# Layer-0 field copies two steps ahead of use, and the rearrangement of a batch a slot sooner

### What does this kernel compute?

```python
e = jnp.stack([tbl_0[ids[:, 0]], ..., tbl_38[ids[:, 38]]], axis=1)   # (2048, 39, 16), fp32
x0 = xk = e
direct = []
for idx, (W, b) in enumerate([(w0, b0), (w1, b1), (w2, b2)]):        # 128 outputs each
    z = jax.nn.relu(jnp.einsum('bhd,bkd,hks->bsd', x0, xk, W) + b[None, :, None])
    if idx != 2:
        xk = z[:, :64, :]
        direct.append(z[:, 64:, :])
    else:
        direct.append(z)
z = jnp.sum(jnp.concatenate(direct, axis=1), axis=-1)                # (2048, 256)
h = jnp.concatenate([z, dense_ctx], axis=1)                          # (2048, 272)
h = jnp.maximum(h @ W_top1 + b_top1, 0.0)
h = jnp.maximum(h @ W_top2 + b_top2, 0.0)
y = h @ W_top3
```

### Which lines change?

ScalarE's copy of the layer-0 fields of the next slot (`copy_x0`) moves from step 4 to step 9. From batch 2 on, the transposes of a batch move ten and nine steps up, its write to `scratch` stands before the tile loads of the third slot of the batch before, and its rearrangement behind them, no longer in the fourth slot. The lookups' steps follow the transposes. The first slot's `x_rot` and `x_rep` are read from `scratch`, over two queues, and the semaphore of the copies is split in four. The steps of the dense top move, and the program gets 11 more steps at its end.

```diff
--- before.py
+++ after.py
@@ -36,7 +36,7 @@
 
 HIDDEN_AT = {0: LAST[0] + 3, 1: LAST[1] + 2, 2: None}
 DIRECT_AT = {0: LAST[0] + 4, 1: LAST[1] + 2, 2: LAST[2] + 3}
-XR0_AT = LAST[0] + 2
+XR0_AT = STEPS - 2
 ADD_AT = {"01": LAST[1] + 4, "2": LAST[2] + 4}
 
 
@@ -45,10 +45,9 @@
 X_REST = F0 * D - 128 * (X_BLOCKS - 1)
 X_WRITES = 4
 COPIES = 8
-X_AT = (-2 * STEPS + 7, -2 * STEPS + 9)
-TOP_AT = (5 * STEPS + 2, 5 * STEPS + 5, 5 * STEPS + 8, 6 * STEPS + 1, 6 * STEPS + 4)
+TOP_AT = (5 * STEPS + 2, 5 * STEPS + 5, 6 * STEPS + 3, 6 * STEPS + 6, 6 * STEPS + 9)
 SIDE_LAG = 2
-END = SLOTS * STEPS + 3 * STEPS
+END = SLOTS * STEPS + 4 * STEPS
 
 SPLIT = {n: [first + nf + i for layer, first, nf, np_ in sorted(CHUNKS) if layer == n for i in range(np_)]
          for n in range(3)}
@@ -98,7 +97,14 @@
     return sum(has_chunk(s) for s in range(t + 1) if s % STEPS in LAST.values()) - 1
 
 
-SIDES = sorted([(4 * STEPS * n + at, "x", n, i) for n in range(BT) for i, at in enumerate(X_AT) if n > 0]
+
+def x_steps(n):
+
+    first = 4 * STEPS * n - 2 * STEPS
+    return (first + 7, first + 10) if n == 1 else (first - 3, first)
+
+
+SIDES = sorted([(at, "x", n, i) for n in range(1, BT) for i, at in enumerate(x_steps(n))]
                + [(4 * STEPS * n + at, "top", n, i) for n in range(BT) for i, at in enumerate(TOP_AT)])
 SIDE_OF = {s[0]: (place + 3, *s[1:]) for place, s in enumerate(SIDES)}
 assert len(SIDE_OF) == len(SIDES)
@@ -111,8 +117,7 @@
 
 
 def lookup_steps(n):
-    begin, end = 4 * STEPS * n + X_AT[1] - 4 * STEPS + 5, 4 * STEPS * n + X_AT[0] - 3
-    begin = max(begin, 2)
+    begin, end = x_steps(n - 1)[1] + 4 if n > 1 else 2, x_steps(n)[0] - 4
     return [begin + f * (end - begin) // F0 for f in range(F0)]
 
 
@@ -195,7 +200,7 @@
         low_weights = sem("low_weights")
         x_out = sem("x_out")
         rows_out = sem("rows_out")
-        copies_out = sem("copies_out")
+        copies_out = [sem(f"copies_out{q}") for q in range(DQ)]
         rep_in = sem("rep_in")
         rot_in = sem("rot_in")
         x_in = [[sem(f"x_in{b}{c}") for c in range(4)] for b in range(2)]
@@ -216,6 +221,15 @@
 
         block = ctx.enter_context(nc.Block())
 
+        def first_rot(queue, tiles):
+
+            queue.wait_ge(x_out, 16 * X_WRITES)
+            rows = scratch[0]
+            for t in tiles:
+                windows = bass.AP(tensor=rows.tensor, offset=rows.offset + t * D * 128,
+                                  ap=[[D * 128, F0], [T0 * D * 128, 3], [1, C]])
+                queue.dma_start(x_rot[0:3 * F0, t], windows).then_inc(rot_in, 16)
+
         def x_tiles(g, c):
             return x[:, g % 2, 5 * c:5 * c + 5]
 
@@ -231,28 +245,33 @@
                 sp.dma_start(twice, x_t[:, 0:2]).then_inc(x_out, 16)
                 sp.dma_start(to[F0 * D + 256:X_ROWS * D], x_t[0:(X_ROWS - F0) * D - 256, 2]).then_inc(x_out, 16)
 
-            def copy_rows(n):
+            def by_block(n):
+                return scratch[n].rearrange("(r q e) s -> r q (e s)", q=DQ, e=DQ)
+
+            def order_rows(n):
                 sp.wait_ge(x_out, (n + 1) * 16 * X_WRITES)
-                rows = scratch[n].rearrange("(r q e) s -> r q (e s)", q=DQ, e=DQ)
-                sp.dma_start(rows_dram[n].rearrange("q r c -> r q c"), rows).then_inc(rows_out, 16)
-                for q in range(DQ):
-                    for a in range(2):
-                        half = rows[a * T12:(a + 1) * T12, q].unsqueeze(0).to_broadcast([COPIES, T12, C])
-                        to = copies[n, q, a * COPIES:(a + 1) * COPIES].rearrange("k (t c) -> k t c", c=C)
-                        sp.dma_start(to, half).then_inc(copies_out, 16)
+                sp.dma_start(rows_dram[n].rearrange("q r c -> r q c"), by_block(n)).then_inc(rows_out, 16)
+
+            def copy_rows(n, q):
+                for a in range(2):
+                    half = by_block(n)[a * T12:(a + 1) * T12, q].unsqueeze(0).to_broadcast([COPIES, T12, C])
+                    to = copies[n, q, a * COPIES:(a + 1) * COPIES].rearrange("k (t c) -> k t c", c=C)
+                    sp.dma_start(to, half).then_inc(copies_out[q], 16)
 
             def load_rep(g):
                 if g > 0:
                     sp.wait_ge(x0_ready, g)
-                if g % 4 == 0:
-                    sp.wait_ge(rows_out, (g // 4 + 1) * 16)
-                rows = rows_dram[g // 4, g % 4, 0:F0].unsqueeze(1).to_broadcast([F0, 3, C])
-                sp.dma_start(x_rep[0:3 * F0], rows).then_inc(rep_in, 16)
+                if g == 0:
+                    rows = by_block(0)[0:F0, 0]
+                else:
+                    if g % 4 == 0 or g == 1:
+                        sp.wait_ge(rows_out, (g // 4 + 1) * 16)
+                    rows = rows_dram[g // 4, g % 4, 0:F0]
+                sp.dma_start(x_rep[0:3 * F0], rows.unsqueeze(1).to_broadcast([F0, 3, C])).then_inc(rep_in, 16)
 
             def load_rot(g):
 
-                if g > 0:
-                    sp.wait_ge(mult_s, chunks((g - 1) * STEPS + LAST[0]))
+                sp.wait_ge(mult_s, chunks((g - 1) * STEPS + LAST[0]))
                 rows = rows_dram[g // 4, g % 4]
                 windows = bass.AP(tensor=rows.tensor, offset=rows.offset, ap=[[C, F0], [T0 * C, 3], [1, T0 * C]])
                 sp.dma_start(x_rot[0:3 * F0], windows).then_inc(rot_in, 16)
@@ -263,8 +282,8 @@
                 if before >= 0:
                     t = (before + 1) * STEPS + FIRST[2] + c
                     sp.wait_ge(mult_s, chunks(t))
-                if g % 4 == 0 and c == 0:
-                    sp.wait_ge(copies_out, (g // 4 + 1) * 16 * 2 * DQ)
+                if c == 0:
+                    sp.wait_ge(copies_out[g % 4], (g // 4 + 1) * 16 * 2)
                 rows = copies[g // 4, g % 4, :, 5 * c * C:5 * (c + 1) * C]
                 sp.dma_start(x_tiles(g, c), rows.unsqueeze(1).to_broadcast([2 * COPIES, HALF // COPIES, 5 * C])
                              ).then_inc(x_in[g % 2][c], 16)
@@ -291,27 +310,43 @@
             load_ids(1)
             sp.wait_ge(pads, 1)
             x_to_scratch(0)
-            copy_rows(0)
+            sp.wait_ge(x_out, 16 * X_WRITES)
             load_rep(0)
-            load_rot(0)
+            first_rot(sp, range(T0 // 2))
+            copy_rows(0, 0)
+            order_rows(0)
             for c in range(4):
                 load_x(0, c)
+            for q in range(1, DQ):
+                copy_rows(0, q)
             for g in range(SLOTS):
+
+                if g == 3:
+                    order_rows(1)
+                    for q in range(DQ):
+                        copy_rows(1, q)
                 if g % 4 == 3:
                     load_dense(g // 4)
                 if g + 1 < SLOTS:
-                    if (g + 1) % 4 == 0:
-                        copy_rows((g + 1) // 4)
                     load_rep(g + 1)
                     load_rot(g + 1)
+                if g % 4 == 2 and 2 < g and g + 2 < SLOTS:
+                    x_to_scratch((g + 2) // 4)
+                if g + 1 < SLOTS:
                     if g == 0:
                         sp.wait_ge(low_weights, 3)
                     for c in range(4):
                         load_x(g + 1, c)
                 if g % 4 == 2 and g + 2 < SLOTS:
-                    x_to_scratch((g + 2) // 4)
-                    if (g + 2) // 4 + 1 < BT:
-                        load_ids((g + 2) // 4 + 1)
+                    n = (g + 2) // 4
+                    if n == 1:
+                        x_to_scratch(1)
+                    else:
+                        order_rows(n)
+                        for q in range(DQ):
+                            copy_rows(n, q)
+                    if n + 1 < BT:
+                        load_ids(n + 1)
             sp.wait_ge(y_free, 16 * BT)
 
         @block.gpsimd
@@ -463,6 +498,7 @@
             act.wait_ge(pads, 1)
             x_side(0, 0, 1)
             x_side(0, 1, 2)
+            first_rot(act, range(T0 // 2, T0))
             copy_x0(0)
             for t in range(END):
                 now = layer_at(t, HIDDEN_AT)
@@ -497,7 +533,7 @@
                 g, k = column(t), chunks(t) - 1
                 if layer == 0:
                     if t % STEPS == 0:
-                        dve.wait_ge(rot_in, (g + 1) * 16)
+                        dve.wait_ge(rot_in, (g + T0) * 16)
                         dve.wait_ge(x0_ready, g + 1)
                 else:
                     c = first // 5
```

### Where does the old version spend its time?

One profiled execution on the slowest core, in us unless ns is written; L12 is line 12 of the kernel. 1 busy time (PEld: TensorE's weight loads), 2 busy tenths in 40 slices (PEclk: granted clock), 3 DMA queues, 4 the chain that ended last, 5 costly groups with the idle time before them and its releaser, 6 DMA issues.

```text
span 2893.9 us, 22167 instructions
## 1 busy us (share of the span) xinstructions
PE 2633.8 (91%) x7824; PEld 1448.8 (50%) x7824; DVE 1707.4 (59%) x723; ACT 917.1 (32%) x1177; POOL 2042.4 (71%) x1812
## 2 busy tenths in 40 slices
PE   0498999989998998999999999998999999999998
PEld 0254545545454554545545454554545445454554
DVE  1265666656565665656656556665656556556663
ACT  0133333333233233333333233333323323333332
POOL 6286868677686877767687685867868577685545
PEclk9899999999999999999999999999999989999998
DMA  3988687786876878687687777778688677777850
GB/s 102 215 203 200 163 211 195 174 213 166 205 184 178 197 182 220 159 207 188 167 208 189 196 167 207 187 178 217 165 197 196 185 174 189 197 167 199 199 145 1
DMA packets 120016, 527.66 MB, mean 182 GB/s; under 512 B 21312, under 2 KB 47056, under 8 KB 79392
## 3 DMA queue, kind: packets, MB, share of 16 engines
q1 hardware_dynamic: 99904, 521.08, 71.9%
q0 software_dynamic: 19968, 5.15, 2.1%
q10 hardware_dynamic: 32, 0.01, 0.0%
HBM read 518.29 MB, written 57.68 MB: 199 GB/s over the span
## 4 chain that ended last, share of the span: by engine, by line
PE 72%; POOL 12%; issue 6%; DVE 5%; DMA 2%; ACT 1%; SPq 0%; POOLq 0%; DVEq 0%; ACTq 0%
PE z L586 48%; PE z L598 8%; PE z L594 7%; PE z L593 7%; POOL low L333 7%; DVE prod L512 5%; POOL emb L320 4%; POOL total L343 1%; ACT high L452 1%; DMA x_rep<-rows_dram 1%; PE side L567 1%; PE side L563 1%; PE side L561 1%; DMA copies<-scratch 1%; PE side L562 0%
## 5 line engine op out<-in xcount | busy, mean ns | idle before, releaser
L512 DVE TENSOR_TENSOR prod<-x,y 128x2560 f32<-128x2560 f32 x512 | 1429.0, 2819 | 670.1 <-PE z L598 426.7
L333 POOL TENSOR_TENSOR low<-prod,high 128x512 fp32r<-128x512 f32 x1024 | 1286.8, 1282 | 658.1 <-ACT high L452 601.2
L452 ACT ACTIVATE high<-prod 128x1024 fp32r<-128x1024 f32 x512 | 540.5, 1058 | 1158.1 <-DVE prod L512 1156.6
L586 PE MATMUL z<-prod,w2f 128*128 128x512 f32 x1536 | 752.0, 628 | 4.3 <-DVE prod L512 4.3
L586 PE MATMUL z<-prod,w1f 128*128 128x512 f32 x1536 | 704.5, 595 | 18.7 <-DVE prod L512 18.7
L320 POOL DMA_INDIRECT emb<-in_tbl,ids_sb x624 | 595.2, 954 | 165.6 <-issue 128.9
L512 DVE TENSOR_TENSOR prod<-x_rot,x 128x1024 f32<-128x1024 f32 (+1 forms) x192 | 268.4, 1399 | 473.9 <-PE z L598 402.6
L586 PEld LDWEIGHTS z<-prod,w2f 128*128 128x128 f32 x1536 | 306.9, 201 | 327.0 <-issue 308.2
L586 PE MATMUL z<-prod,w0f 128*128 128x512 f32 x896 | 404.0, 597 | 40.8 <-DVE prod L512 40.8
L586 PEld LDWEIGHTS z<-prod,w1f 128*128 128x128 f32 x1536 | 288.4, 190 | 285.8 <-issue 247.2
L593 PE MATMUL z<-high,w2h 128*128 128x512 f32 x512 | 308.3, 602 | 55.3 <-ACT high L452 55.3
(11 more groups left out here) (39 smaller groups left out, 845.2 us busy)
## 6 DMA issues: line engine op xcount, KB each, us to landing
x<-copies SPq DMA_DIRECT2D x256, 1280.0 KB, 17.7
x_rot<-rows_dram SPq DMA_DIRECT2D x64, 1638.0 KB
copies<-scratch SPq DMA_DIRECT2D x128, 320.0 KB
x_rep<-rows_dram SPq DMA_DIRECT2D x64, 234.0 KB
emb<-in_tbl,ids_sb POOLq DMA_INDIRECT x624, 6.5
rows_dram<-scratch SPq DMA_DIRECT2D x16, 480.0 KB, 4.5
scratch<-x_t SPq DMA_DIRECT2D x16, 256.0 KB, 2.4
x<-in_w SPq DMA_DIRECT2D x2, 1280.0 KB, 9.6
```

Source lines behind the costliest of these rows:

```text
L333: ins = nc.gpsimd.tensor_tensor(low[:, k % RING_L, i], prod[:, k % RING_S, nf + i], high[:, k % RING_H, i].bitcast(FP32), ALU.subtract)
L452: nc.scalar.activation(high[:, k % RING_H, 0:np_], prod[:, k % RING_S, nf:nf + np_], ACT.Copy).then_inc(high_p, 1)
L512: nc.vector.tensor_tensor(prod[:, k % RING_S, 0:nf + np_], a, b, ALU.mult).then_inc(mult_s, 1)
L586: ins = nc.tensor.matmul(bank, wf[layer][:, FULL[layer].index(first + i)], prod[:, k % RING_S, i], start=begin and i == 0, stop=end and i ...
```

### What were the times without the change?

| what | value |
|---|---|
| median of 3 runs | 2891.06 us (2890.04 to 2894.39) |
| the profiled execution | 2895.71 us, span 2893.9 us |
| TensorE matmuls busy | 2633.8 us (91%) |
| GpSimd busy | 2042.4 us (71%) |
| VectorE busy | 1707.4 us (59%) |
| ScalarE busy | 917.1 us (32%) |
| mean granted clock of TensorE | 0.965 |
| SyncE's queue, share of the 16 DMA engines' span | 71.9% |
| TensorE waiting for low parts (GpSimd) | 78.9 us, 56 times, longest 3.3 |
| TensorE waiting for products (VectorE) | 63.9 us, 3 times, longest 40.8 |
| TensorE waiting for high parts (ScalarE) | 55.3 us, 15 times, longest 6.6 |
| TensorE waiting for the first embeddings | 53.7 us, once |

### Did it help?

The edit cost 15.4% of the run time.

| | before | after |
|---|---|---|
| median (4 runs each) | 2892.72 us | 3336.24 us |
| the profiled execution | 2895.71 us, span 2893.9 | 3334.1 us, span 3332.3 |
| TensorE matmuls busy | 2633.8 us (91%) | 2612.2 us (78%) |
| TensorE waiting for low parts | 78.9 us, 56 times | 603.7 us, 85 times, longest 39.8 |
| mean granted clock of TensorE | 0.965 | 0.909 |

The change makes the kernel slower: ratio 1.1539, 95% interval 1.151 to 1.1568. The forecast was 3240 us with a range of 3140 to 3310, so the direction is right, the size is 96 us too small, and the time lies above the range.

What follows compares the result with a forecast made beforehand. The prediction took TensorE to bound the kernel, losing time where transfer order holds up the engines feeding it. It summed 2891 - 30 - 110 + 490 = 3241 us and predicted 3240 us, range 3140 to 3310 us.

Steps and rivals of the forecast that it cites:

- GpSimd, and TensorE with it, stands for about 35 us, plus 3 to 4 us of half clock, thirteen times: Ids load for batches 2 to 14, issued behind four tile loads and the rearrangement: thirteen times 38 us, 490 us lost.
- At the boundaries 4.2 plus about 3.2 us, times 15, makes 110 us: 15 batch boundaries: later copy and earlier rearrangement both remove the x_rep wait and the half clock after it, saving 110 us.
- 30 us saved at the start: Kernel start: copy at step 9 and first tiles taken straight from scratch shorten ScalarE's 33.62 us wait, saving 30 us.
- The queue doesn't keep the ids behind the bulk, they land in about 6 us as before: Rival on the ids load in SyncE's queue: nothing stalls, kernel ends near 2755 us; chance of faster 0.13.

### Why the direction was right and the time 96 us too low

The main cause of the slowdown is the place of one small transfer. The load of the next batch's ids (20 KB) was issued by SyncE behind four tile loads (5.1 MB) and the rearrangement (3 MB), while the lookups that need it had moved up to the fifth step of the same slot; GpSimd waits for it ahead of the subtraction that TensorE needs. GpSimd stood 13 times for 40.2 us on average (522.8 us in all), and the slots in which it did took 80.9 us and not 39.9. With that load alone moved ahead of the bulk, the kernel took 2827.0 us and not 3336.2; put between the tile loads and the rearrangement, 3143.6 us. So 509 us of the time hang on this order.

The mechanism was forecast; what failed are sizes. The stalls cost 532 us and not 490, the start gave 4.5 us and not 30, and a cost of 18 us in the other slots, in which pauses of GpSimd have the largest part, had no term at all.

**"GpSimd, and TensorE with it, stands for about 35 us, plus 3 to 4 us of half clock, thirteen times": right in mechanism and count, 3 us a batch too small.** I had the ids land at 405 us when GpSimd asks at 369, in the time of the kernel before. Counted from the x_rot load of that slot, the forecast has 10 us to the asking and 46 us to the landing; the trace has 9.3 and 49.3. What was undersized are the tile loads. I had them through 29 us after the x_rot load. With the ids put right behind them the ids were there after 34.5 us (405.10 less 370.60). I had counted the 5.1 MB of tiles alone, and 2.1 MB (x_rot and the writes to scratch) had been issued just ahead of them; at the same 220 GB/s all 7.2 MB make 33 us. The rearrangement was not undersized: I allowed it 17 us, and it added 14.8. In all, a stall was 40.2 us and not 35, and a slot grew by 41.0 us and not 38: 532 us against 490.

**"At the boundaries 4.2 plus about 3.2 us, times 15, makes 110 us": right in the sum, in part by luck.** The fourth slots of 14 batches fell from 48.1 to 40.3 us, 109 us: 7.8 us and not 7.4 at each, at 14 boundaries and not 15. The first boundary gained nothing (49.3 and 50.4 us). Its rearrangement kept its place in the queue, and its first transfer went out 13.5 us after the slot's first product where it had been 3.5 (224.07 against 210.61, and 219.52 against 216.01), as the second transpose of that batch had moved a step later; the next x_rot load stands behind it, and VectorE waited 9.37 us for that one where ScalarE had waited for x_rep before. The cause of the gain was taken too widely: I credited both the later copy and the earlier rearrangement. The kernel before with the copy at step 9 and nothing else took 2778.5 us and had 106.5 of those 109 us. The late copy suffices, since x_rep was 11 us late at a boundary and the copy moved by 5 steps of about 4 us.

**"30 us saved at the start": wrong, it is 4.5 us.** The first product came 16.7 us earlier (78.3 against 94.9 us), but slot 0 then took 55.0 us in place of 40.1. Six copies of the remaining blocks, 22 us to issue, now stand between the first tiles and the second slot's x_rep and x_rot, as the timeline after shows:

```profile
81.95 2.74 SPq L288 DMA_DIRECT2D x<-copies  x4
84.73 22.06 SPq L259 DMA_DIRECT2D copies<-scratch  x6
106.90 2.08 SPq L270 DMA_DIRECT2D x_rep<-rows_dram  x1
109.02 0.81 SPq L277 DMA_DIRECT2D x_rot<-rows_dram  x1
```

```profile
133.29 4.01 DVE L548 TENSOR_TENSOR prod<-x_rot,x 128x1536 f32<-128x1536 f32 x3 [21.64 <-DMA x_rot<-rows_dram]
```

It looks like the same fault as with the ids, small urgent loads behind bulk, and I looked for it at one place and not at the other. This term is off by 25 us. That moving those six copies would recover it was not tried. The kernel before with the late copy alone reached slot 2 at 164.5 us, earlier than with the whole change (170.5), so nothing in these runs shows a gain from the new order of the start.

**A term that was missing: +18 us in the other slots (all but the first two, the thirteen with the stall and the fourteen at boundaries).** In all six traces GpSimd pauses at the same lookups, the 114th and every 113th after it. Before, the first of these pauses was 3.29 us, early in a slot, in steps where no subtraction was due; with the lookups of a batch in other steps it is 10.90 us, and the subtraction behind it lets TensorE stand 11.55 us. Slot 5 took 56.8 us against 42.8. The timeline after:

```profile
326.11 0.95 POOL L355 DMA_INDIRECT emb<-in_tbl,ids_sb  x1 [10.90 <-issue]
...
332.12 1.22 PE L634 MATMUL z<-low,w2h 128*128 128x512 f32 x2 [11.55 <-POOL low L368]
```

The five slots with a pause took 38.8 us more than the same slots before, two others that had had one before took 9.0 us less, and the rest of these slots together 11 us less: that is the 18. That the pauses cost more because of the lookups' new steps is read from the traces; no run moved the lookups alone.

Together 42 for the stalls, 25 for the start, 18 for the other slots and 1 for the boundaries make 86 of the 96 us, and 1 more lies behind the last slot's start. The rest are no steps of the forecast: the slots are counted in profiled executions, of which the one before was 5 us above the 2891 us that the sum starts from and the one after 2 us below the median, and the sum was rounded by 1 us.

**"The queue doesn't keep the ids behind the bulk, they land in about 6 us as before" was the way to the other side, at 2755 us.** It did not happen: they landed about 11 us after an issue that itself came 38 us after the slot's x_rot load (404.08 against 366.16 us), and 21 us after their issue when only tile loads were ahead. The "6 us as before" was a misreading: the median of 6.4 us in the view of ids_sb counts the lookups too, and the load of the ids alone had landed in 1.9 us. The price was too good by 57 to 72 us: with the ids free of the bulk the kernel takes 2812 to 2827 us, and would have been 2.4 to 2.9% faster than before. It is also 34 to 49 us slower than with the late copy alone (2778.5 us), so the rest of the change costs time even where the ids are on time; by the starts, most of that lies in the slots with a pause and in the start. The Trainium skill (DMA: Bandwidth & Descriptors, "Queues, rings and completion order") says that on each DMA engine the descriptors of a queue are consumed in ring order and that an engine takes turns between the queues that have work. The traces agree with the first half, with 21.1 us behind the tile loads against 7.2 us ahead of them (medians); on the second, the load from ScalarE's queue fits (5.2 us), but does not prove it, as it went out ahead of most of the bulk.

### What carries over to other kernels?

Where one engine issues all transfers in program order, list for each transfer what stands ahead of it in bytes and when its reader asks; here a 20 KB load behind four tile loads and a rearrangement landed no sooner than they had passed, and the issue itself slowed behind them. When work is moved earlier, move its small prerequisites ahead of it (here 509 us), or give them a queue of their own (2812.4 us, in the one form tried). And before a costly reordering is made to hide a wait, try the one-line way: here the late copy alone brought 4%, needed nothing else, and was faster than every form of the whole change.

### What did the runs show of the hardware that I had not expected?

- The issue of a transfer is no fixed cost: eight copies of 320 KB took SyncE 8.85 us in an idle queue and 23.4 to 24.5 us behind four tile loads (slot 6 of the changed kernel and of the three kernels with the ids moved).
- Lookups (indirect transfers of 128 rows by GpSimd) pause for 3.2 to 12.3 us at the 114th, 227th, 340th, 453rd and 566th of 624, in all six traces, whatever the time or the schedule. Why 113 is open; what a pause costs hangs on whether a subtraction stands right behind it.
- TensorE's clock stayed at 1.2 GHz for the first matmuls after a stall of 38.7 us (granted clock 0.50 from 416 to 421 us) and was back at 2.4 GHz in the next 5 us (0.99). With that, a slot grew by 41.0 us for a mean stall of GpSimd of 40.2.
